# Weight sums on ScalarE alone, raw quarters in two rooms, down weights behind the values' round trip

## The chip, the cores and the metric

One Trainium2 chip, 8 cores. All cores run the same program, each on 2 of the 16 sequences, with no traffic between cores. The metric is the device time of the slowest core in microseconds. Engines: PE (TensorE), DVE (VectorE), ACT (ScalarE), Pool (GpSimd), and SP (SyncE), which here only issues DMAs.

## The reference, cut to what matters

```python
# x (16, 64, 512), ctx (16, 1601, 512); 16 heads of 32
def xattn(q, k, v, mask, ...):       # cross attention, softmax over 1601 keys
    return softmax(where(mask == 0, -1e9, (q@w_q.T+b_q) @ (k@w_k.T+b_k).T / sqrt(32))) @ (v@w_v.T+b_v) @ w_o.T + b_o
def attn(x, ...):                    # self attention over 64 rows, rotary factors of one position
    ...
def _weight_quant(w):
    scale = 1.0 / clip(mean(abs(w)), 1e-5)
    return clip(round(w * scale), -1.0, 1.0) / scale         # ternary weights
def _act_quant(x):                   # 8-bit rows, scale by the row's largest magnitude
    ...
def ffn(x, w_gate, w_up, w_down):    # inner width 2048
    gate, up = silu(bitlinear(x, w_gate)), bitlinear(x, w_up)
    return bitlinear(gate * up, w_down)

x = x + xattn(layernorm(x), ctx, ctx, mask, ...)
x = x + attn(layernorm(x), ...)
x = x + ffn(layernorm(x), w_gate, w_up, w_down)
```

## The kernel before

**Shape of the work.** A core has 128 rows (2 sequences b of 64). For each sequence the 1601 context rows stand in four tiles c0 to c3 of 2, 4, 4 and 3 chunks of 128. PE makes keys and values from them in "fills", each one PSUM bank: 29 per sequence, 16 of keys and 13 of values (one a chunk). A fill is 12 matmuls, since weights and tiles are split into a high and a low part. ACT or DVE empties each fill (the set ON_VECTOR says which) into kT or v_sb, and a fill waits until the one three before it is emptied.

**Phases.** Cross attention runs in four phases (b, s), s being the half of the heads. The lists in PHASES write out the order by hand, and each engine walks the same list and does its own part of each entry. "scores" n is a quarter of the keys on PE; DVE then caps each of four heads (adds the mask, keeps the smallest value), and the next scores wait for these caps. "exp" i is ACT's exponential and then DVE's normalising. "turn" i is 13 PE transposes, which ACT and DVE copy to probT. "weigh" and "late" are the products with the values, for s = 0 and s = 1; a chunk's product waits until its fill is emptied, and in phase (1, 1) the first "late" waits for all four turns to be copied. "outputs" moves the products to oT.

**Weight sums.** For the ternary weights each of the three FFN matrices is read twice, in quarters of 1 MB (128 x 2048 floats). First for the sums of magnitudes: SP loads a quarter into a ring of three buffers and an engine sums it into wpart ("gate sum", "up sum", "down sum"). ACT sums with an activation of Abs; the last two down quarters are summed by DVE. "total" (DVE), then a matmul against ones (PE) and "mean" (DVE) give the scale of each matrix, wscale.

**Ternaries.** Then a quarter is loaded again (load_again), into one of four rooms AGAIN_AT: room 0 in tile c0, rooms 2 and 3 in tile c1, room 1 in the first part of kT. Pool scales it and adds MAGIC (pool_ternary, in the order (matrix, quarter) of TERNARY), ACT or DVE subtracts MAGIC, which rounds (ROUNDED_ON_ACT says which), and DVE clips to -1..1 ("ternary" n in the lists). A room is loaded again only after the quarter before in it is rounded. The rooms of a tile are free when the last fill that reads it is done (tile_used). SP issues everything in program order, so a wait of one load holds all behind it.

**Projection weights.** aw_v, aw_k and aw_q of the self attention are split like the others: the high part on ACT (act_aw_high), the low part on DVE for v and q and on Pool for k. aw_v_hi is laid over room 0 and aw_k_hi over room 1. "value weights" near the end of phase (1, 1) is the split of aw_v, on ACT ahead of fill 57, the last one.

**The tail.** Output projection of the cross attention (x16 matmuls of L487), h, turned rows, products for v, k and q, v_row written to DRAM and read back in another order as v2 (L1226, L1231), scores, softmax, products, output projection (again L487), third normalisation, quantisation to 8 bits, gate and up (L589), gating, quantisation and down (L605). Before the change ACT issues the loads of the down quarters for their second reading ahead of sqrt 1, in act_tail. pe_warm are matmuls without use, placed into PE's waits.

## Time and profile before

| | |
|---|---|
| median of 3 runs | 294.73 us (292.97 to 311.97) |
| the profiled execution | 294.91 us, span 292.8 us |
| spans of the eight cores | 284.1 to 292.8 us, the slowest is core 2 |
| busy on core 2: PE, DVE, ACT, Pool | 272.9, 169.4, 143.1, 37.9 us |
| granted clock of PE, mean of core 2 | 0.937 |
| DMA | 43.95 MB, mean 150 GB/s |

Busy time is from the profiler; the span is first to last instruction of one core. The granted clock is in parts of the full 2.4 GHz, so 0.5 is the lower level, 1.2 GHz. The profiled execution is one of its own, beside the three runs. The timelines show each instruction or merged run of instructions with its start.

### The profile page before, as it was taken

To read this page: it belongs to the slowest core of one execution; us is meant where nothing else is said; L and a number is where in the kernel's file an instruction comes from. 1 tells how busy PE (TensorE), PEld (TensorE's weight loads), DVE (VectorE), ACT (ScalarE), POOL (GpSimd) and SP (SyncE) were. 2 spreads that over 40 slices of the span, in tenths; PEclk is the share of its full clock that TensorE was granted. 3 is DMA by queue.
4 is the path that set the end of the run, shared out by engine and by line. 5 is a ranking of instruction groups with operands and counts; after the bars stand their busy time and mean duration, and the time that the engine had idled before them with its cause. 6 is when DMAs were issued, how large, how long until landed. Compare 5 with 4: busy or idle time off the path is not lost.

```text
span 292.8 us, 5728 instructions; the slowest of 8 cores (284.1 to 292.8 us)
## 1 busy us (share of the span) xinstructions
PE 272.9 (93%) x2421; PEld 206.4 (70%) x2421; DVE 169.4 (58%) x361; ACT 143.1 (49%) x181; POOL 37.9 (13%) x36
## 2 busy tenths in 40 slices
PE   6899999999999999899999979999999389869996
PEld 2788976798666888777788836788876278546345
DVE  1366556762538551605764575656355738895783
ACT  3457293983125664303688800567343336337431
POOL 1020000000000000000000020200555075620010
PEclk9998898999999999999989986999988879998999
DMA  5999993002012041209963431206999898820001
GB/s 121 244 287 257 350 291 131 0 3 72 2 43 103 0 146 24 69 17 280 319 252 143 151 138 22 123 0 198 287 298 378 280 276 274 350 38 0 2 0 36
DMA packets 14856, 43.95 MB, mean 150 GB/s; under 512 B 3824, under 2 KB 7664, under 8 KB 10864
## 3 DMA queue, kind: packets, MB, share of 16 engines
q1 hardware_dynamic: 14256, 39.41, 42.9%
q10 hardware_dynamic: 576, 4.19, 4.0%
q8 instruction: 19, 0.31, 0.4%
q14 instruction: 5, 0.04, 0.0%
HBM read 43.07 MB, written 0.52 MB: 149 GB/s over the span
## 4 chain that ended last, share of the span: by engine, by line
PE 46%; issue 23%; DVE 12%; DMA 8%; SPq 4%; ACT 3%; POOL 3%; DVEq 0%; POOLq 0%; ACTq 0%
PE PS L350 10%; PE PS L351 8%; PE PS L355 8%; DMA aw_v<-in_aw_v 5%; PE PS L417 4%; DMA c_raw<-in_ctx 3%; PE PS L402 3%; PE PS L589 2%; PE PS L441 2%; PE PS L487 2%; SPq L1153 2%; PE PS L460 1%; POOL kT L1133 1%; POOL again L1133 1%; DVE tern_up L985 1%
## 5 line engine op out<-in xcount | busy, mean ns | idle before, releaser
L350 PE MATMUL PS<-c_hi,wk_hi 128*128 128x512 f32 (+2 forms) x128 | 48.8, 387 | 2.3 <-ACT c_hi L692 1.5
L351 PE MATMUL PS<-c_hi,wk_lo 128*128 128x512 f32 (+2 forms) x128 | 46.0, 365 | 0.0
L350 PE MATMUL PS<-wv_hi,c_hi 128*128 128x512 f32 (+1 forms) x104 | 44.8, 431 | 0.0
L351 PE MATMUL PS<-wv_hi,c_lo 128*128 128x512 f32 (+1 forms) x104 | 42.5, 409 | 0.0
L355 PE MATMUL PS<-c_lo,wk_hi 128*128 128x512 f32 (+2 forms) x128 | 35.9, 364 | 0.0
L350 PEld LDWEIGHTS PS<-c_hi,wk_hi 128*128 128x128 f32 x128 | 26.5, 207 | 12.0 <-issue 4.3
L831 DVE CUSTOM_DVE_ANT_0 prob<-PS,nmask,nmax 128x402 f32<-128x402 f32 x48 | 27.7, 633 | 11.6 <-PE PS L402 11.5
L355 PE MATMUL PS<-wv_lo,c_hi 128*128 128x512 f32 (+1 forms) x104 | 33.6, 405 | 0.0
L634 ACT ACTIVATE v_sb<-PS 128x512 f32<-128x512 f32 (+1 forms) x20 | 11.9, 595 | 42.5 <-PE PS L355 42.4
L351 PEld LDWEIGHTS PS<-c_hi,wk_lo 128*128 128x128 f32 x128 | 26.8, 210 | 2.4
L706 ACT ACTIVATE prob<-prob,nmax 128x1608 f32<-128x1608 f32 x16 | 26.1, 1631 | 2.7 <-DVE nmax L831 2.7
L350 PEld LDWEIGHTS PS<-wv_hi,c_hi 128*128 128x128 f32 (+1 forms) x104 | 20.0, 192 | 10.5 <-ACT v_sb L634 2.5
L355 PEld LDWEIGHTS PS<-c_lo,wk_hi 128*128 128x128 f32 x128 | 24.5, 207 | 2.8
L417 PE MATMUL PS<-ident,prob 128*128 128x128 f32 (+1 forms) x208 | 25.7, 275 | 0.2 <-issue 0.2
L417 PEld LDWEIGHTS PS<-ident,prob 128*128 128x128 f32 (+1 forms) x208 | 23.4, 140 | 2.4 <-issue 0.4
L355 PEld LDWEIGHTS PS<-wv_lo,c_hi 128*128 128x128 f32 (+1 forms) x104 | 20.0, 193 | 5.4
L1133 POOL TENSOR_SCALAR kT<-kT,wscale 128x2048 f32<-128x2048 f32 x2 | 4.0, 1986 | 152.3 <-DMA kT<-in_w_gate 152.3
L351 PEld LDWEIGHTS PS<-wv_hi,c_lo 128*128 128x128 f32 (+1 forms) x104 | 20.1, 193 | 4.1
L807 DVE TENSOR_TENSOR c_lo<-c_raw,c_hi 128x1024 fp32r<-128x1024 f32 (+2 forms) x16 | 15.6, 994 | 12.0 <-ACT c_hi L692 11.7
L662 ACT ACTIVATE kT<-PS,bk_col 128x512 f32<-128x512 f32 (+2 forms) x24 | 13.7, 578 | 17.4 <-PE PS L355 17.4
L681 ACT ACTIVATE probT<-PS 128x1024 f32<-128x1024 f32 x16 | 16.4, 1027 | 11.0 <-PE PS L417 10.8
L441 PE MATMUL PS<-probT,v_sb 128*32 128x64 f32 (+1 forms) x832 | 15.4, 229 | 5.4 <-ACT v_sb L634 4.7
(195 smaller groups left out, 396.6 us busy)
## 6 DMA issues: line engine op xcount, KB each, us to landing
c_raw<-in_ctx SPq DMA_DIRECT2D x8, 512.0 KB, 6.2
gate_in<-in_w_gate SPq DMA_DIRECT2D x4, 1024.0 KB, 19.4
up_in<-in_w_up SPq DMA_DIRECT2D x4, 1024.0 KB, 9.6
up_in<-in_w_down SPq DMA_DIRECT2D x4, 1024.0 KB, 6.5
again<-in_w_up SPq DMA_DIRECT2D x4, 1024.0 KB, 10.8
down_in<-in_w_down ACTq DMA_DIRECT2D x4, 1024.0 KB, 10.9
kT<-in_w_gate SPq DMA_DIRECT2D x2, 1024.0 KB, 8.0
again<-in_w_gate SPq DMA_DIRECT2D x2, 1024.0 KB, 7.9
```

Source lines behind the costliest of these rows:

```text
L350: pe.matmul(psum, lh, rh, start=(half == 0 and i == 0), stop=False)
L351: pe.matmul(psum, ll, rh, start=False, stop=False)
L355: last = pe.matmul(psum, lh, rl, start=False, stop=(half == 1 and i == n - 1))
L417: mm = pe.transpose(PS[0:keys.stop - keys.start, c // 4, c % 4 * P:(c % 4 + 1) * P], prob[s][i][:, keys], ident[:, :])
L441: mm = pe.matmul(dst[DK * i:DK * i + DK, :], v_sb[0:m, c, head:head + DK], probT[s][i][0:m, c, h * S:(h + 1) * S], start=(c == 0 and not ( ...
L634: return eng.activation(dst, src, ACT.Copy)
L662: ins = eng.activation(dst, src, ACT.Identity, bias=bk_col[:, i:i + 1])
L681: ins = eng.activation(dst[:, 0:8, :].rearrange("p c n -> p (c n)"), PS[:, 0:2, :].rearrange("p j n -> p (j n)"), ACT.Copy)
L706: act.activation(prob[s][i][:, 0:S2W], prob[s][i][:, 0:S2W], ACT.Exp, scale=-1.0, bias=nmax[:, i, SB - 1:SB], accum_out=rsum[:, i:i + 1]). ...
L807: dve.tensor_tensor(lo, raw, hi.bitcast(F32), ALU.subtract).then_inc(ready, 1)
L831: dve.tensor_tensor_reduce(prob[s][i][:, keys], PS[:, i, 0:SW], nmask[:, keys], 1.0, nmax[:, i, n - 1:n] if n else BIG, ALU.add, ALU.min, ...
L1133: pool.tensor_scalar(raw, raw, wscale[:, i:i + 1], MAGIC, ALU.mult, ALU.add).then_inc(w_scaled, 1)
```

## The change

Ten edits: (1) all sums of the down weights on ACT; the loads of the last two go through the first 2048 floats a partition of kT ("late", one semaphore) instead of the ring. (2) These two sums stand in phase (1, 1), and total 1, total 2 and mean 2 stand later. (3) Gate and up quarters use rooms 0 and 1 by turns, and rooms 2 and 3 for (1,0) and (1,1); room 1 is now the same part of kT. (4) ACT rounds (0,0), ahead of exponential 0 of phase (1, 1), (1,1), (1,3), (2,1) and (2,3); "round" n in the lists is ACT's rounding, "ternary" n is DVE's part. (5) All ternaries of gate and up are done in phase (1, 1). (6) SP's order of reloads is new. (7) aw_v_lo is made on Pool. (8) The down quarters are loaded by SP behind the reads of v2. (9) Pool's addition of bias o waits for the turned queries. (10) The ternaries of the down weights stand at other places of the tail.

```diff
-AGAIN_AT = ((1, 0, 1, 2), (3, 0, 2, 3))
+AGAIN_AT = ((0, 1, 0, 1), (2, 3, 0, 1))
-ROUNDED_ON_ACT = {(0, 1), (0, 3), (1, 1), (1, 3), (2, 0), (2, 2), (2, 3)}
+ROUNDED_ON_ACT = {(0, 0), (1, 1), (1, 3), (2, 1), (2, 3)}
+IN_RING = QUARTERS + 2
-SUMMED_ON_ACT = 2
...
     (1, 0):
-             ("fill", 42), ("turn", 2), ("down sum", 1), ("fill", 43), ("turn", 3), ("down sum", 2), ("fill", 44),
-             ("down sum", 3)],
+             ("fill", 42), ("turn", 2), ("down sum", 1), ("fill", 43), ("turn", 3), ("fill", 44)],
-    (1, 1): [("total", 1), ("scores", 0), ("fill", 45), ("mean", 1), ("scores", 1), ("fill", 46), ("total", 2), ("scores", 2),
-             ("fill", 47), ("mean", 2), ("scores", 3), ("exp", 0), ("fill", 48), ("exp", 1), ("fill", 49), ("turn", 0),
-             ("exp", 2), ("ternary", 0), ("fill", 50), ("turn", 1), ("exp", 3), ("weigh", (0, 4)), ("ternary", 1), ("fill", 51),
-             ("turn", 2), ("ternary", 2), ("fill", 52), ("turn", 3), ("ternary", 3), ("root table", 0), ("fill", 53),
-             ("weigh", (4, 7)), ("ternary", 4), ("fill", 54), ("late", (0, 4)), ("ternary", 5), ("centre rows", 0),
-             ("fill", 55), ("weigh", (7, 10)), ("late", (4, 5)), ("centre", 0), ("fill", 56), ("value weights", 0),
+    (1, 1): [("scores", 0), ("total", 1), ("down sum", 2), ("fill", 45), ("mean", 1), ("scores", 1), ("fill", 46),
+             ("down sum", 3), ("scores", 2), ("fill", 47), ("scores", 3), ("round", 0), ("exp", 0), ("fill", 48), ("exp", 1),
+             ("total", 2), ("fill", 49), ("turn", 0), ("exp", 2), ("mean", 2), ("ternary", 0), ("ternary", 1), ("fill", 50), ("turn", 1),
+             ("exp", 3), ("weigh", (0, 4)), ("ternary", 2), ("fill", 51), ("turn", 2), ("ternary", 3), ("fill", 52),
+             ("turn", 3), ("root table", 0), ("fill", 53), ("round", 5), ("ternary", 4), ("ternary", 5), ("weigh", (4, 7)), ("fill", 54),
+             ("ternary", 6), ("late", (0, 4)), ("centre rows", 0), ("round", 7), ("fill", 55), ("ternary", 7), ("weigh", (7, 10)),
+             ("late", (4, 5)), ("centre", 0), ("fill", 56), ("value weights", 0), ("late", (5, 9)), ("fill", 57),
...
+            if n >= IN_RING:
+                return key_room[:, 0:FF], raw_loaded["late"][0], 16 * (n - IN_RING + 1)
...
-                    act_aw_high(act, "v", (1, 1))
+                    act_aw_high(act, "v", (1, 2))
...
         def act_tail(act):
-            act_aw_high(act, "k", (0, 2))
+            act_aw_high(act, "k", (1, 3))
...
-            for q in range(QUARTERS):
-                act.dma_start(down_in[q][:, :], w_down[:, q * FF:(q + 1) * FF]).then_inc(raw_loaded["down"][q], 16)
             act_sqrt(act, 1)
             act_table(act, 0, ACT.Exp)
-            act_round(act, 1, 3)
-            act_round(act, 2, 0)
...
             act_table(act, 3, ACT.Sqrt)
-            act_round(act, 2, 2)
-            act_round(act, 2, 3)
+            act_round(act, 2, 1)
...
             act_table(act, 4, ACT.Silu)
+            act_round(act, 2, 3)
...
@@ dve_cap, n == 0 of phase (1, 1)
-                dve.wait_ge(wpart_ready, 2 * QUARTERS + SUMMED_ON_ACT)
-                dve.wait_ge(wpart_added, QUARTERS - SUMMED_ON_ACT)
+                dve.wait_ge(wpart_ready, QUARTERS + IN_RING)
...
@@ dve_tail
-            for n in range(6, 9):
-                dve_ternary(dve, *TERNARY[n])
...
-            for n in range(9, 11):
-                dve_ternary(dve, *TERNARY[n])
+            for q in range(2):
+                dve_ternary(dve, 2, q)
...
-            dve_ternary(dve, 2, 3)
+            for q in range(2, QUARTERS):
+                dve_ternary(dve, 2, q)
...
@@ sync
-                if n >= RING:
+                if RING <= n < IN_RING:
                     sp.wait_ge(wpart_ready, QUARTERS + n - RING + 1)
+                elif n == IN_RING:
+                    sp.wait_ge(qk_done, 16 * (2 * B - 1))
+                elif n > IN_RING:
+                    sp.wait_ge(wpart_ready, QUARTERS + n)
...
-            sp.wait_ge(qk_done, 16 * (2 * B - 1))
+            tile_used(0)
             load_again(0, 0)
-            tile_used(0)
+            sp.wait_ge(wpart_ready, 3 * QUARTERS)
             load_again(0, 1)
             load_again(0, 2)
             tile_used(1)
-            load_again(0, 3)
             load_again(1, 0)
             load_again(1, 1)
+            load_again(0, 3)
+            load_again(1, 2)
+            load_again(1, 3)
             sp.wait_ge(capped, 16 * 2 * B)
             load_bias("v", ab_v)
             load_bias("q", ab_q)
-            load_again(1, 2)
-            load_again(1, 3)
             tile_used(2)
...
@@ sync, behind the reads of v2
+            for q in range(QUARTERS):
+                sp.dma_start(down_in[q][:, :], w_down[:, q * FF:(q + 1) * FF]).then_inc(raw_loaded["down"][q], 16)
...
@@ gpsimd
-            pool.wait_ge(aw_hi_ready["k"], 1)
...
+            for name in ("v", "k"):
+                pool.wait_ge(aw_hi_ready[name], 1)
...
             pool.wait_ge(ln_ready[1], 2)
+            pool.wait_ge(qk_turned, 3)
```

## Rows read from the trace of the kernel before

**Rows 1.** Spans and mean granted clock by core.

```profile
core 2: 292.8 us, clock 0.937
```

**Rows 2.** DVE's timeline, core 2: start, us, instruction, idle before and its end.

```profile
169.52 2.27 DVE L972 TENSOR_REDUCE wpart<-up_in 128x1 f32<-128x2048 f32 x1
...
188.40 1.06 DVE L840 TENSOR_SCALAR prob<-prob,rinv 128x1608 f32<-128x1608 f32 x1
...
206.85 1.23 DVE L985 TENSOR_SCALAR tern_gate<-kT 128x2048 bf16<-128x2048 f32 x1 [3.32 <-POOL kT L1133]
...
208.73 0.68 DVE L685 COPY probT<-PS 128x512 f32<-128x512 f32 x1
...
249.00 1.56 DVE L1035 TENSOR_TENSOR k_row<-k_row,gain 128x512 f32<-128x512 f32 x1
...
256.97 2.73 DVE L985 TENSOR_SCALAR tern_up<-again 128x2048 bf16<-128x2048 f32 x1
...
261.55 0.20 DVE L1059 RECIPROCAL rl<-PS 128x8 f32<-128x8 f32 x1
...
276.58 0.75 DVE L1095 SCALAR_TENSOR_TENSOR gated<-PS,dq_up,gated 128x512 f32<-128x512 f32 x1 [1.51 <-ACT gated L793]
277.37 0.69 DVE L1098 TENSOR_REDUCE peaks<-gated 128x1 f32<-128x512 f32 x1
...
281.65 0.75 DVE L1095 SCALAR_TENSOR_TENSOR gated<-PS,dq_up,gated 128x512 f32<-128x512 f32 x1 [0.26 <-PE PS L589]
```

**Rows 3.** Busy by engine, granted clock, DMA share, GB/s, one stretch, core 2.

```profile
174.10:180.80 6.70, 6.66 (x28) 4.17 (x28) 2.48 (x9) 0.00 (x0) 0.45 (x1) 0.53 0.00 0
```

**Rows 4.** PE's timeline, core 2.

```profile
174.14 1.65 PE L402 MATMUL PS<-kT,qT 32*64 32x402 f32 x16 [1.85 <-DVE nmax L831]
...
191.38 1.58 PE L417 MATMUL PS<-ident,prob 128*128 128x128 f32 x13
...
195.59 1.58 PE L417 MATMUL PS<-ident,prob 128*128 128x128 f32 x13
...
213.61 1.26 PE L441 MATMUL PS<-probT,v_sb 128*32 128x64 f32 x64
...
233.00 1.08 PE L441 MATMUL PS<-probT,v_sb 65*32 65x64 f32 x32 [4.66 <-ACT v_sb L634]
235.14 5.34 PE L487 MATMUL PS<-aw_xo,oT 128*128 128x256 f32 x16 [1.05 <-DVE oT L847]
...
260.07 1.14 PE L561 MATMUL PS<-v,pT 64*64 64x33 f32 x64 [1.64 <-DMA v<-v_scratch]
```

**Rows 5.** ACT's timeline, core 2.

```profile
186.44 1.64 ACT L706 ACTIVATE prob<-prob,nmax 128x1608 f32<-128x1608 f32 x1 [1.03 <-DVE nmax L831]
...
230.56 1.91 ACT L692 ACTIVATE aw_v_hi<-aw_v 128x2048 fp32r<-128x2048 f32 x1 [7.12 <-DMA aw_v<-in_aw_v]
```

**Rows 6.** PE's timeline, core 0, the two projections.

```profile
228.65 6.20 PE L487 MATMUL PS<-aw_xo,oT 128*128 128x256 f32 x16 [1.35 <-DVE oT L847]
...
257.76 3.69 PE L487 MATMUL PS<-aw_o,oT 128*128 128x256 f32 x16
```

**Rows 7.** SP's timeline, core 2.

```profile
180.95 0.33 SPq L1188 DMA_DIRECT2D again<-in_w_gate  x1
198.09 0.33 SPq L1188 DMA_DIRECT2D kT<-in_w_gate  x1
```

**Rows 8.** Pool's timeline, core 2.

```profile
185.86 1.97 POOL L1133 TENSOR_SCALAR again<-again,wscale 128x2048 f32<-128x2048 f32 x1 [11.31 <-DMA again<-in_w_gate]
...
212.72 1.98 POOL L1133 TENSOR_SCALAR again<-again,wscale 128x2048 f32<-128x2048 f32 x1 [1.29 <-DMA again<-in_w_up]
...
247.31 2.71 POOL L1133 TENSOR_SCALAR down_in<-down_in,wscale 128x2048 f32<-128x2048 f32 x1 [1.98 <-DMA down_in<-in_w_down]
```

**Rows 9.** DMA issues of the page: count, KB each, median us to landing.

```profile
v_scratch<-v_row SPq DMA_DIRECT2D x1, 256.0 KB, 8.9
...
out_rows<-x_res SPq DMA_DIRECT2D x2, 128.0 KB, 1.7
```

More of the change, by code:

```diff
@@ L234, in build @@
         tern_gate = Area(wk_at, c_at[0]).put("tern_gate", [P, FFN_W], BF16)
[L235 to L236 removed]
+        key_room = kT[:, :, :].rearrange("p g n -> p (g n)")
+        tern_up = key_room[:, FF:FF + FFN_W // 2].bitcast(BF16)
         late = Area(c_at[1], c_at[2])
[L238 to L239 removed]
+        again_at = (c_at[0], kT_at)
+        again = [Area(c_at[0], c_at[1]).put("again0", [P, FF]), None,
                  late.put("again2", [P, FF]), late.put("again3", [P, FF])]
@@ L303, in build @@
         raw_loaded = {n: [sem(f"{n}_loaded{i}") for i in range(k)]
-                      for n, k in (("gate", RING), ("summed", RING), ("again", QUARTERS), ("down", QUARTERS))}
+                      for n, k in (("gate", RING), ("summed", RING), ("late", 1), ("again", QUARTERS), ("down", QUARTERS))}
         wpart_ready, wsum_ready, wsummed, wmean_ready, wscale_ready = (
@@ L626, in again_before @@
         def again_before(i, q):
-            order = [(w, n) for w in range(2) for n in range(QUARTERS)]
-            return [(w, n) for w, n in order[:order.index((i, q))] if AGAIN_AT[w][n] == AGAIN_AT[i][q]]
+            before = TERNARY[:TERNARY.index((i, q))]
+            return [(w, n) for w, n in before if AGAIN_AT[w][n] == AGAIN_AT[i][q]]
         def copy(name, eng, dst, src):
@@ L731, in act_phase @@
                     act_sum(act, 1, n, *summed(n))
-                elif what == "down sum" and n < SUMMED_ON_ACT:
+                elif what == "down sum":
                     act_sum(act, 2, n, *summed(QUARTERS + n))
-                elif what == "ternary":
+                elif what == "round":
                     act_round(act, *TERNARY[n])
@@ L738, in act_phase @@
                 elif what == "value weights":
-                    act_aw_high(act, "v", (1, 1))
+                    act_aw_high(act, "v", (1, 2))
         def act_round(act, i, q):
-            if ROUNDER[TERNARY.index((i, q))] == "act":
-                if i == 1:
-                    act.wait_ge(w_rounded["dve"], rounded(0, 2)[1])
-                act.wait_ge(w_scaled, TERNARY.index((i, q)) + 1)
-                act.activation(tern(i, q), raw_quarter(i, q), ACT.Copy, bias=-MAGIC).then_inc(w_rounded["act"], 1)
+            if (i, q) == (0, 0):
+                act.wait_ge(filled, AT["k", B - 1, TILES - 1, G - 1] + 1)
+            act.wait_ge(w_scaled, TERNARY.index((i, q)) + 1)
+            act.activation(tern(i, q), raw_quarter(i, q), ACT.Copy, bias=-MAGIC).then_inc(w_rounded["act"], 1)
         def act_aw_high(act, name, last_raw):
@@ L890, in dve_phase @@
                     dve_ternary(dve, *TERNARY[n])
-                elif what == "down sum" and n >= SUMMED_ON_ACT:
-                    dve_sum(dve, n)
-                elif what == "value weights":
-                    dve_aw_low(dve, "v")
                 elif what == "centre rows":
@@ L962, in dve_total @@
         def dve_total(dve, i):
-            dve.wait_ge(wpart_ready, QUARTERS * (i + 1) if i < 2 else 2 * QUARTERS + SUMMED_ON_ACT)
-            if i == 2:
-                dve.wait_ge(wpart_added, QUARTERS - SUMMED_ON_ACT)
+            dve.wait_ge(wpart_ready, QUARTERS * (i + 1))
             dve.tensor_reduce(wsum[:, i:i + 1], wpart[:, i, :], AX.X, ALU.add).then_inc(wsum_ready, 1)
-        def dve_sum(dve, q):
-            raw, loaded, count = summed(QUARTERS + q)
-            dve.wait_ge(loaded, count)
-            dve.tensor_reduce(wpart[:, 2, q:q + 1], raw, AX.X, ALU.add, apply_absolute_value=True).then_inc(wpart_added, 1)
         def dve_ternary(dve, i, q):
@@ L1260, in _ @@
             pool.tensor_tensor(x_res[:, :], x_res[:, :], bias_xo[:, :], ALU.add).then_inc(xo_added, 1)
-            for i in range(2):
-                for q in range(QUARTERS):
-                    pool_ternary(pool, i, q)
-            pool.wait_ge(aw_hi_ready["k"], 1)
-            for k in range(KC):
-                ins = pool.tensor_tensor(aw_lo["k"][:, k, :], aw["k"][:, k, :], aw_hi["k"][:, k, :].bitcast(F32), ALU.subtract)
-            ins.then_inc(aw_lo_ready["k"], 1)
+            for i, q in TERNARY[:2 * QUARTERS]:
+                pool_ternary(pool, i, q)
+            for name in ("v", "k"):
+                pool.wait_ge(aw_hi_ready[name], 1)
+                for k in range(KC):
+                    ins = pool.tensor_tensor(aw_lo[name][:, k, :], aw[name][:, k, :], aw_hi[name][:, k, :].bitcast(F32),
+                                             ALU.subtract)
+                ins.then_inc(aw_lo_ready[name], 1)
             pool.wait_ge(pv_done, 2 * G)
```

13 lines of the change are left out of this document (3 added, 10 removed).

## The prediction

> **What bounds the kernel now.** I read the spans of the cores first, then the chain of work that ended last, then the timelines of each engine from 165 us to the end, where all edits lie. The span is that of core 2, 292.8 us [rows 1]. TensorE (PE) is busy nearly all of it, so I looked for the places where it is not busy or runs slowly, and for what ended each.
>
> (a) At 172 us. VectorE (DVE) does two of the down sums, 2.27 us each (the second is shown), ahead of the first caps of phase (1,1) [rows 2]. The scores of slice 1 wait for these caps: PE stands 1.85 us, and in the stretch behind it the granted clock is 0.53 for 6.7 us, about the lower level [rows 3, 4]. Price of the half clock: 6.7 x 0.47 = 3.15 us.
>
> (b) At 228 us. ScalarE (ACT) reaches "value weights" before it empties fill 57 and waits 7.12 us for aw_v [rows 5]. PE waits 4.66 us for that fill, and the projection behind it takes 5.34 us; the other projection of 16 matmuls of the same shape takes 3.69 us on core 0 [rows 4, 6]. Why aw_v is late: its transfer stands behind the raw quarters. The first transfer of that queue is issued at 198.09, once a room is free, and the third has landed at 212.72, which is 14.6 us later [rows 7, 8].
>
> (c) At 259 us. The values' write to DRAM takes 8.9 us to land, with 4 MB of down weights in flight beside it, and only then are its reads issued; an output of half that size lands in 1.7 us [rows 9]. PE waits 1.64 us for the reads [rows 4].
>
> **The change, part by part.** Times are those of core 2 in the profile; a minus is a gain.
>
> 1. The two DVE sums go. They held DVE 4.5 us, more than PE's wait, so without them the caps are done before PE asks; total 1, now behind the caps, is a few tenths: **-1.85 and -3.15 = -5.0**. The sums go to ACT: quarter 2 just before fill 45 and quarter 3 behind fill 46, where ACT has nothing but fills to empty. Each is an activation over 128x2048, 1.91 us as in the row of aw_v_hi [rows 5]. Their loads go through the free half of the keys; I cost them at nothing, since the second is issued at about 170, is wanted when fill 46 is done, and a lone transfer took 4.9 us (issued 180.95, scaled from 185.86) [rows 7, 8]. If the cover were gone, fill 47 would be emptied late and SP's next load with it.
>
> 2. A new wait. Before the first exponential of phase (1,1), ACT now rounds quarter (0,0). That quarter is still issued when fill 46 is done, T = 180.95 in the trace, lands at T+4.9, is scaled in 1.97 and rounded in 1.91: T+8.8 [rows 5, 7, 8]. Queued behind it on ACT are exponential 0, the emptying of fill 48 and exponential 1. From the start of exponential 0 to the end of its normalising is 189.46 - 186.44 = 3.0 us [rows 2, 5], so turn 0 may start at T+11.8 plus hand-overs, about T+12.2. PE is there at 191.38 - 180.95 = T+10.4 [rows 4]: it stands 1.8 us. Then total 2 stands behind normalising 1, which comes about 2.4 us (an exponential of 1.64 and an emptying) after normalising 0, while PE asks for mean 2 right behind turn 0: about 1.0 us more. **+2.8**. Does the clock fall again? Bounds: 0 (the two pauses are parted by the transposes) and 3.15 (the pause of 1.85 us did it before [rows 3]). I take **+2.0**, nearer the row.
>
> 3. The quarters alternate between two rooms. By part 2's times (0,0) and (0,1) are in by about 185 us and (0,2) by 192, in stretches when the queue stood idle. Left behind fill 50's end (195.6, where turn 1 starts [rows 4]) are seven of 1 MB and two biases up to aw_v, where eight and two stood behind 198.09. (0,3) is issued third there, behind (1,0) and (1,1). With the 14.6 us of the third transfer it lands at 210.2; Pool's 1.97, DVE's rounding and clip (208.73 - 206.85 = 1.9) and its copy of turn 3 (0.68) end at 214.8, and PE wants that copy at 213.61 [rows 2, 4, 8]. Landing a microsecond sooner hides it: **0 to +1.2, taken +0.5**. SP queues the reload (1,3) behind that rounding and xo and v behind (1,3). The ten transfers took 230.56 - 198.09 = 32.5 us, 3.8 for each MB; at that rate aw_v lands at 226 to 228 instead of 230.5. ACT splits it in 1.91 and empties fill 57 by 229 to 230.5; PE is ready at 233.00 - 4.66 = 228.3. So the stall of 4.66 becomes 0.7 to 2.1, taken 1.0: **-3.7**. The projection behind it runs at full clock: 3.69 for 5.34, **-1.65** (core 0 has 6.20 there, so others get more [rows 6]). Late after that is nothing of DMA: aw_v_lo moves from DVE to Pool and aw_k_lo stands behind it there. Pool's tensor-tensor work is not fast: I take 5 us for each, 10 together from 228.5, while PE, behind the last weighing, the outputs, the projection, the turns and the values' product, asks for aw_k_lo no sooner than 10 us on. If it were late, each microsecond would count.
>
> 4. Down weights behind the round trip. The write then has an empty queue: bounds 1.7 and 8.9, taken 2.5 us by the output's row. The four reads are issued about 6 us sooner, so PE waits for the copies of the turned exponentials instead, 1.6 sooner. DVE no longer has ternaries between the softmax and the divisions: the first took 2.73, and the first reciprocal came at 261.55, some 0.8 after half of PE's products, which began at 260.07 and last 1.14 [rows 2, 4]. **-2.3** in all. The multiplication of k_row by the gain took 1.56 us from 249.00 on, while Pool's scaling lasted from 247.31 to 250.02 [rows 2, 8]; Pool is idle there now, and 1.02 of it goes: **-1.0**. Pool's own bias addition waits for the turned queries; its reader is the addition behind the output projection, so it costs nothing.
>
> The Trainium skill, "SBUF — State Buffer", section "SBUF: two separate sides", says that DVE and GpSimd share a pair of ports as a lock: who starts first holds it for a whole instruction. The trace agrees: 250.02 is 1.02 us after the multiplication began, and 1.56 less that is 0.54. By the rule the same lock would cost once or twice 1.97 us, less what has passed, where Pool now scales down quarters.
>
> 5. That is the other side of part 4. The down weights are issued some 10 us later against the work around them (behind the reads, no longer ahead of the write), so Pool scales the last one or two beside the third normalisation and the first quantisation of DVE. Bounds 0 and 1.97 each; the nearest row is the rounding that took 2.73 where another takes 1.23 [rows 2]. One partly hit: **+0.8**.
>
> 6. ACT now rounds (2,3) behind the table load for SiLU and before gate tile 0: the first product on DVE starts 1.9 later (276.58 to 278.4). Until the last it catches up: tiles come every (281.65 - 276.58)/3 = 1.69 by PE, and DVE needs 0.75 + 0.69 and a hand-over, 1.47 [rows 2]. 1.8 - 3 x 0.22 = **+1.1**. The DVE work on (2,2) hides behind ACT's.
>
> **Sum:** -5.0 + 2.8 + 2.0 + 0.5 - 3.7 - 1.65 - 2.3 - 1.0 + 0.8 + 1.1 = -6.45. The profiled execution took 294.91 us, 2.1 more than its span and 0.2 from the median of 294.73. 294.9 - 6.45 = 288.5. Since core 0 gains 0.9 more in the projection than core 2 and the slowest core may be another, I go to **288.0 us**.
>
> **Rivals.**
> - *The clock stays up and the hand-overs are short.* For it: the transposes between the pauses. Against it: (a). Part 2 costs 1 less and no clock: 288.0 - 3.0 = 285.0.
> - *The change doesn't do what it says: aw_v is still what ends the wait.* If the reloads stay chained through rounding and land as late relative to PE as before, the stall of 4.66 and the slow projection stay: 288.0 + 3.7 + 1.65 = 293.3. For it: (1,3), xo and v still stand behind a rounding. Against it: 1 MB fewer and a start 2.5 us sooner.
> - *Slower: DVE is held at the rounding of (0,3).* Place: just ahead of its copy of turn 3, for which the late weighing waits. It decides from a landing of (0,3) about 3 us later than I took; at 5 us later PE stands 5 more, the clock falls again (3.15), and the last weighing's stall returns (3.7): 288.0 + 11.9 = 299.9. For it: (0,3) is third in a queue whose third took 14.6 us. Against it: that queue was longer.
> - *The tail.* PE idles about 1.5 us before the last transposes instead of 0.4; if the clock falls there, 3.15 at most: 291.2.
>
> **How the numbers follow.** Forecast 0.50 (286 to 290), clock stays up 0.20, aw_v as late 0.15, DVE held 0.08, tail 0.07. A measurement of this kernel can tell about 2%, which is 5.9 us: faster is below 288.8. Two thirds of the forecast's case and all of the first rival: 0.53. Within 2%: a third of the forecast's, the aw_v case, most of the tail: 0.37. Slower: 0.10. The range goes from 284, under the first rival by the bounds of parts 3 and 5, to 293.5, over aw_v's case; it leaves out the slower rival and some of the edges.
>
> **What the new profile would show.** Right: no idle PE before scores 1 of phase (1,1) and no half clock behind it; a pause of 1.5 to 2 before turn 0; under 2 before the last weighing; the write of the values landed in about 2.5; PE's products with the values following ACT's copies; DVE's first gated product waiting for ACT. Wrong: exponential 0 not held by the rounding, a long PE pause at the late weighing or for aw_k_lo, or the old wait for aw_v.

## The result: no gain, 294.13 us beside 292.74 us

| | median | runs |
|---|---|---|
| kernel before | 292.74 us | 20 |
| changed kernel | 294.13 us | 20 |
| ratio | 1.0054 | 95% interval 1.0031 to 1.0077 |

The forecast was 288.0 us with a range of 284.0 to 293.5. The changed kernel is a hair slower than before. Its profiled execution took 294.55 us, and the slowest core is again core 2. Its spans lie from 280.5 to 292.5 us: three cores are under 283 us and four over 288, so the waits that the slow cores have and the fast ones don't are the ones to look at.

The page's first group of lines for core 2 (engine, busy us, instructions) has PE busy 8 us less than before, though the span is the same. PE's work didn't shrink; it ran at a higher granted clock (0.965 in the mean, 0.937 before), and what that gave stands as 8 us more of idle time.

```profile
PE 264.8 (91%) x2420; PEld 199.6 (68%) x2421; DVE 170.7 (58%) x360; ACT 143.3 (49%) x183; POOL 45.7 (16%) x40
```

PE's timeline after, core 2 (start, us, instruction, idle before and its end). Each bracket is a pause.

```profile
161.77 1.61 PE L416 MATMUL PS<-ident,prob 128*128 128x128 f32 x13 [0.19 <-issue]
...
169.06 0.93 PE L401 MATMUL PS<-kT,qT 32*64 32x402 f32 x16
...
187.77 3.04 PE L416 MATMUL PS<-ident,prob 128*128 128x128 f32 x13 [4.27 <-DVE prob L836]
...
214.98 1.10 PE L440 MATMUL PS<-probT,v_sb 128*32 128x64 f32 x64 [2.18 <-issue]
...
220.66 0.65 PE L440 MATMUL PS<-probT,v_sb 128*32 128x64 f32 x32 [1.01 <-DVE v_sb L636]
...
228.17 1.77 PE L440 MATMUL PS<-probT,v_sb 128*32 128x64 f32 x112
233.81 5.38 PE L486 MATMUL PS<-aw_xo,oT 128*128 128x256 f32 x16 [3.87 <-DVE oT L843]
...
258.96 3.69 PE L486 MATMUL PS<-aw_o,oT 128*128 128x256 f32 x16 [0.15 <-ACT oT L774]
...
271.49 0.49 PE L579 MATMUL PS<-ident_b,hq 128*128 128x128 bf16 x4 [4.09 <-DVE hq L1064]
```

The granted clock and the busy time of the engines in four stretches, same core (columns as in [rows 3]):

```profile
165.00:184.00 19.00, 18.50 (x128) 12.28 (x126) 10.66 (x37) 6.93 (x8) 1.97 (x1) 1.00 0.48 166
188.00:192.00 4.00, 4.00 (x18) 3.77 (x18) 1.92 (x4) 1.32 (x3) 1.97 (x1) 0.50 0.01 4
234.00:238.00 4.00, 4.00 (x12) 3.21 (x12) 1.09 (x4) 1.91 (x1) 0.54 (x1) 0.57 1.01 413
270.00:274.00 4.00, 2.29 (x9) 1.03 (x11) 3.64 (x11) 2.67 (x5) 0.00 (x0) 0.75 0.00 0
```

The pause at 172 us and the half clock behind it are gone, as forecast: 1.00 in the first stretch. But turn 0 now waits 4.27 us and runs at 0.50, and behind the new pause of 3.87 us the projection runs at 0.57. The two executions reach turn 3 of phase (1,0), the last step ahead of all edits, at different times; PE's line and DVE's of v_row in the kernel before, core 2:

```profile
164.41 1.61 PE L417 MATMUL PS<-ident,prob 128*128 128x128 f32 x13 [0.19 <-issue]
```

```profile
245.22 0.75 DVE L1017 SCALAR_TENSOR_TENSOR v_row<-PS,root,bias_v 128x512 f32<-128x512 f32 x1 [0.28 <-PE PS L498]
```

Counted from that turn (164.41 before, 161.77 after), the other times of before from [rows 1, 2, 4] and, for the second output projection and the quantised rows, 263.55 and 273.65:

| start of | before | after | lead | forecast lead |
|---|---|---|---|---|
| scores 1 of phase (1,1) | 9.73 | 7.29 | 2.4 | 1.85 |
| turn 0 | 26.97 | 26.00 | 1.0 | 3.2 |
| output projection | 70.73 | 72.04 | -1.3 | 3.4 |
| v_row on DVE | 80.81 | 82.17 | -1.4 | 5.0 |
| second output projection | 99.14 | 97.19 | 2.0 | 8.3 |
| transposes of the quantised rows | 109.24 | 109.72 | -0.5 | 7.5 |
| end of the span | 128.4 | 130.7 | -2.3 | 6.4 |

The spans agree only because this execution came to that turn 2.6 us sooner, and no edit lies ahead of it: from 134 to 154 us the granted clock of core 2 is 0.90 in the kernel before, with stretches at 0.81, neither of the two levels, and 1.00 in the changed kernel. That alone is 2.0 us. The pages have a row for PE's clock with one digit for each fortieth of the span, where 0.81 is an 8 if it fills most of its fortieth; first before, then after:

```profile
PEclk9998898999999999999989986999988879998999
```

```profile
PEclk9699999999999999999999999779999979999799
```

All eight cores of that one execution had 0.81 for 8 us or more ahead of 50 us, and cores 0 to 3 had it again from 212 to 224 us, with PE busy all the time. The 49 other executions of the kernel before that the ratios below use, on four chips, took 290.7 to 295.3 us, at a granted clock of 0.963 to 0.978 in the mean of the cores, where this one has 0.947. So the prediction was read from an execution with an unusually low clock, and leads against it look better than they are: 2.3 us of the stretch from turn 0 to the projection is 12 us at 0.81 that the changed kernel didn't have.

The way from v_row to the second projection gives the 3.3 us forecast for part 4. All other stretches fall short: 2.2 us by turn 0, 2.5 from there to the projection, 1.7 in the projection, 1.7 and 0.7 in the tail. The pause before turn 0 took more (4.27 us) than the half clock that is gone behind scores 1 had cost on this core (6.71 us from scores 1 to scores 2 before, 3.84 now). These lines say who kept PE waiting; Pool, then DVE, then ACT:

```profile
208.54 1.98 POOL L1113 TENSOR_SCALAR kT<-kT,wscale 128x2048 f32<-128x2048 f32 x1 [17.65 <-DMA kT<-in_w_gate]
...
227.45 5.34 POOL L1254 TENSOR_TENSOR aw_v_lo<-aw_v,aw_v_hi 128x512 fp32r<-128x512 f32 x4 [5.69 <-ACT aw_v_hi L693]
...
260.43 1.99 POOL L1113 TENSOR_SCALAR down_in<-down_in,wscale 128x2048 f32<-128x2048 f32 x1 [1.84 <-DMA down_in<-in_w_down]
```

```profile
185.81 1.90 DVE L836 TENSOR_SCALAR prob<-prob,rinv 128x1608 f32<-128x1608 f32 x1
...
228.80 4.67 DVE L863 TENSOR_SCALAR aw_xo<-aw_xo,wo_mean 128x512 f32<-128x512 f32 x4
233.39 0.85 DVE L843 TENSOR_SCALAR oT<-PS,bv_col 128x64 f32<-128x64 f32 x4
...
243.94 0.75 DVE L998 SCALAR_TENSOR_TENSOR v_row<-PS,root,bias_v 128x512 f32<-128x512 f32 x1 [0.69 <-PE PS L497]
...
264.39 1.73 DVE L963 TENSOR_SCALAR tern_down<-tern_down 128x2048 bf16<-128x2048 bf16 x1 [3.81 <-ACT tern_down L748]
266.04 0.41 DVE L915 TENSOR_TENSOR x_res<-PS,x_res 128x256 f32<-128x256 f32 x1
```

```profile
225.45 1.92 ACT L693 ACTIVATE aw_v_hi<-aw_v 128x2048 fp32r<-128x2048 f32 x1 [0.52 <-DMA aw_v<-in_aw_v]
...
262.45 1.91 ACT L748 ACTIVATE tern_down<-down_in 128x2048 bf16<-128x2048 f32 x1 [1.65 <-POOL down_in L1113]
```

The old wait for aw_v is gone: ACT splits it at 225.45, and PE makes the last weighing (228.17) without a pause. But Pool makes aw_v_lo from 227.45 to 232.8, and DVE's centring beside it, four steps that took 1.67 us before, takes 4.67. The outputs stand behind the centring. In the tail the projection is done at 262.65, but its addition on DVE starts at 266.04: ahead of it in DVE's program stands the clip of (2,1), which waits for ACT's rounding, and that for Pool's scaling of a quarter that comes late.

### The profile page after: what moved, and what is told of

Its sections match the earlier page's. It is cut to its first block, busy times and chain, and to the rows that moved or that the text cites. A ratio compares the mean times of both kernels' runs of the same rounds, so it can differ in the third digit from the quotient of the medians.

```text
span 292.5 us, 5729 instructions; the slowest of 8 cores (280.5 to 292.5 us)
## 1 busy us (share of the span) xinstructions
PE 264.8 (91%) x2420; PEld 199.6 (68%) x2421; DVE 170.7 (58%) x360; ACT 143.3 (49%) x183; POOL 45.7 (16%) x40
## 4 chain that ended last, share of the span: by engine, by line
PE 43%; issue 26%; DVE 14%; DMA 5%; POOL 5%; SPq 4%; ACT 1%; POOLq 0%; DVEq 0%
PE PS L349 9%; PE PS L350 8%; PE PS L354 8%; DMA wk_raw<-in_xw_k 5%; PE PS L416 4%; PE PS L588 3%; PE PS L401 3%; PE PS L440 2%; PE PS L486 2%; SPq L1133 2%; DVE aw_xo L863 2%; DVE kT L966 2%; SPq L1122 1%; POOL down_in L1113 1%; POOL kT L1113 1%
## 5 line engine op out<-in xcount | busy, mean ns | idle before, releaser
L349 PE MATMUL PS<-c_hi,wk_hi 128*128 128x512 f32 (+2 forms) x128 | 46.8, 372 | 2.9 <-ACT c_hi L693 2.6
L350 PE MATMUL PS<-c_hi,wk_lo 128*128 128x512 f32 (+2 forms) x128 | 44.5, 354 | 0.0
L349 PE MATMUL PS<-wv_hi,c_hi 128*128 128x512 f32 (+1 forms) x104 | 43.8, 421 | 0.0
L1113 POOL TENSOR_SCALAR again<-again,wscale 128x2048 f32<-128x2048 f32 x5 | 12.3, 2476 | 145.1 <-DMA again<-in_w_gate 145.1
L354 PE MATMUL PS<-c_lo,wk_hi 128*128 128x512 f32 (+2 forms) x128 | 34.5, 352 | 0.0
L349 PEld LDWEIGHTS PS<-c_hi,wk_hi 128*128 128x128 f32 x128 | 25.2, 197 | 11.6 <-issue 4.3
L416 PE MATMUL PS<-ident,prob 128*128 128x128 f32 (+1 forms) x208 | 26.8, 282 | 4.5 <-DVE prob L836 4.3
L350 PEld LDWEIGHTS PS<-c_hi,wk_lo 128*128 128x128 f32 x128 | 25.3, 198 | 2.3
L354 PEld LDWEIGHTS PS<-c_lo,wk_hi 128*128 128x128 f32 x128 | 23.3, 197 | 2.9
L471 PE MATMUL PS<-ones 128*128 128x512 bf16 x69 | 19.0, 421 | 1.0 <-POOL ones L1226 1.0
```

Of the source, the lines that this page charges most:

```text
L349: pe.matmul(psum, lh, rh, start=(half == 0 and i == 0), stop=False)
L350: pe.matmul(psum, ll, rh, start=False, stop=False)
L354: last = pe.matmul(psum, lh, rl, start=False, stop=(half == 1 and i == n - 1))
L416: mm = pe.transpose(PS[0:keys.stop - keys.start, c // 4, c % 4 * P:(c % 4 + 1) * P], prob[s][i][:, keys], ident[:, :])
L471: pe.matmul(PS[:, bank, :].rearrange("p (a n) -> p a n", a=2), halves[:, 0:P], halves.unsqueeze(1).to_broadcast([P, 2, 2 * P]), start=True ...
L1113: pool.tensor_scalar(raw, raw, wscale[:, i:i + 1], MAGIC, ALU.mult, ALU.add).then_inc(w_scaled, 1)
```

## The experiments

Three theories. **Queue**: each new pause comes from one step placed ahead of a critical one on the same engine; moving the step gives the time back. **Port**: DVE is slow wherever Pool works beside it, so moving Pool's work gives it back. **Transfer**: what counts is in which order the 1 MB quarters land. "Against the change" is (ratio - 1.0054) x 292; all ratios are to the kernel before on the same chip. The intervals are 0.7 to 1.4 us to each side, 2.0 for e4 and 2.5 for e10, so differences of 1 us are not told apart. Only e5 and e12 are faster than before by more than 2% over their whole interval.

| kernel | ratio, 95% interval | against the change |
|---|---|---|
| e1 low parts on Pool behind the centring | 0.9973 (0.9939 to 1.0008) | -2.4 us |
| e2 round (0,0) behind exponential 1 | 1.0032 (1.0000 to 1.0063) | -0.6 |
| e3 clip of (2,1) behind the quantisation | 0.9965 (0.9923 to 1.0007) | -2.6 |
| e4 quarter (0,3) loaded first | 0.9848 (0.9781 to 0.9915) | -6.0 |
| e5 all four | 0.9763 (0.9740 to 0.9786) | -8.5 |
| e6 down loads on ACT again | 1.0143 (1.0104 to 1.0181) | +2.6 |
| e7 e4 and e2 | 0.9880 (0.9833 to 0.9927) | -5.1 |
| e8 e4, e1 and e3 | 0.9795 (0.9764 to 0.9826) | -7.6 |
| e9 kernel before, all sums on ACT | 1.0079 (1.0036 to 1.0123) | (+2.3 against before) |
| e10 e5, Pool held in the tail | 0.9742 (0.9656 to 0.9828) | -9.1 |
| e11 aw_v_lo on DVE again | 0.9966 (0.9930 to 1.0002) | -2.6 |
| e12 e10, gating ahead of the ternaries | 0.9700 (0.9652 to 0.9748) | -10.3 |

**e1**

```diff
             for name in ("v", "k"):
+                pool.wait_ge(wo_centred, 2 + KC)     # once, ahead of "v"
                 pool.wait_ge(aw_hi_ready[name], 1)
```

> The changed kernel with one wait more: GpSimd begins the low part of aw_v only when VectorE has centred aw_xo. Port theory (VectorE's centring is blocked by GpSimd's subtraction): the four centring instructions take 1.7 us instead of 4.67, TensorE's pause before the output projection falls from 3.9 to about 1.2 us, the projection runs at full clock (3.7 for 5.4), and the kernel is 3 to 4 us faster than the changed one (294.1), since aw_k_lo comes later and takes 1 back: about 290.8. Transfer theory (the waits only stand in for late transfers, the next one takes over): within 1 us of the changed kernel, 293 to 295.

The centring is back at 1.7 us and the projection at full clock (DVE and PE, core 5, the slowest):

```profile
227.75 1.68 DVE L863 TENSOR_SCALAR aw_xo<-aw_xo,wo_mean 128x512 f32<-128x512 f32 x4
```

```profile
229.76 3.69 PE L486 MATMUL PS<-aw_xo,oT 128*128 128x256 f32 x16 [0.30 <-DVE oT L843]
238.06 2.07 PE L497 MATMUL PS<-aw_v_hi,hT_hi 128*128 128x512 f32 x4 [2.86 <-ACT hT_hi L635]
```

The port theory holds for this pause: Pool's wait is the only edit. Expected were 3 to 4 us, 2.4 came. Not all of it is kept: the products for v now wait 2.86 us, since ACT has the split of aw_k, which waits for its landing, ahead of the copy of hT_hi. The pause had hidden that.

**e2**

```diff
-... ("scores", 3), ("round", 0), ("exp", 0), ("fill", 48), ("exp", 1), ("total", 2), ("fill", 49), ("turn", 0), ...
+... ("scores", 3), ("exp", 0), ("fill", 48), ("exp", 1), ("total", 2), ("fill", 49), ("round", 0), ("turn", 0), ...
```

> The changed kernel with ScalarE's rounding of (0,0) behind exponentials 0 and 1 and fill 49 instead of ahead of exponential 0. Order theory (the rounding holds the exponentials, turn 0 stands and the clock falls): the pause of 4.3 us before turn 0 goes, no half clock behind it, 5 to 7 us faster than the changed kernel: about 288. Transfer theory: the same time comes back at the late weighing or at aw_v, since the queue of the quarters ends when it did: 293 or more.

PE of core 0, the slowest: no pause before turn 0 is left but 1.05 us for the sum, and 4.75 us before the late weighing, where core 2 of the changed kernel has 2.18 and core 0 has 0.25.

```profile
185.50 0.38 PE L480 MATMUL PS<-wsum,ones 128*128 128x1 f32 x2 [1.05 <-DVE wsum L956]
...
211.82 1.93 PE L440 MATMUL PS<-probT,v_sb 128*32 128x64 f32 x64 [4.75 <-issue]
```

PE came earlier to a turn 3 whose copy stands on DVE behind the ternary of (0,3), and that behind a landing. The pause moved there.

**e3** takes `dve_ternary(2, 1)` from before the third normalisation to behind the copy of the quantised rows.

> The changed kernel with VectorE's clip of down quarter 1 moved from ahead of the residual addition to behind the quantisation. Order theory: the addition follows the output projection at once (3.3 us sooner), TensorE no longer stands 4 us before the turns of hq and its clock stays up: 3.5 to 4.5 us faster than the changed kernel, about 290. Rival (GpSimd's scalings of the last two down quarters block VectorE there through the ports): the chain from the addition to hq takes 7 to 9 us instead of 5.1 and at most 1.5 us is gained.

The pause before the quantised rows falls to 1.54 us on the slowest core, and 2.6 us are won, more than the rival's 1.5 and less than the 3.5 to 4.5 of the queue theory. Both are at work: the clip no longer holds the addition, but from the addition to the transposes it is now 7.0 us (262.19 to 269.17), where core 2 of the changed kernel has 5.5. DVE's line of the same core shows what is next: a step over a single column, 0.22 us in the changed kernel (269.34), takes 1.35 while Pool scales from 265.27 to 267.25.

```profile
265.89 1.35 DVE L926 SCALAR_TENSOR_TENSOR root<-root,root,root 128x1 f32<-128x1 f32 x1
```

**e4**

```diff
+            load_again(0, 3)
             load_again(1, 0)
             load_again(1, 1)
-            load_again(0, 3)
```

> The changed kernel with the reload of gate quarter 3 issued ahead of up quarters 0 and 1. Order theory (its place in the queue holds VectorE and through it the copy of turn 3): it lands some 6 us sooner, the pause before the late weighing (2.2 us on core 2, up to 4.5 on others) goes: 2 to 3 us faster than the changed kernel, about 291.5. Port theory: VectorE's ternaries stay twice as long beside GpSimd's scalings, so the pause of 1.0 us for fill 54 stays or grows, and less than 1 us is gained.

This alone gives 6 us (the interval says 4 to 8), twice what was expected. PE (core 3, the slowest) has no pause at the late weighing, and the projection runs at full clock although Pool still makes aw_v_lo at that time. Pool's lines say how. Pool scales (0,3) ahead of (1,0), (1,1) and (1,2). In the changed kernel it was issued behind the first two of them, and once it had landed Pool scaled the three others without a break in 8.37 us (2.79 each), beside DVE's ternaries; now each is scaled as it lands, 2.0 to 2.2 us. The centring has moved up to 224.03 and is hit for 1 us of its 2.69, not 3. The transfers behind it moved too: (1,3), whose room waits until (0,3) is rounded, is issued at 204.77, where core 2 of the changed kernel issues it at 211.80, and ACT begins the split of aw_v at 223.16, not 225.45.

```profile
201.51 1.97 POOL L1113 TENSOR_SCALAR kT<-kT,wscale 128x2048 f32<-128x2048 f32 x1 [11.43 <-DMA kT<-in_w_gate]
205.41 2.00 POOL L1113 TENSOR_SCALAR again<-again,wscale 128x2048 f32<-128x2048 f32 x1 [1.93 <-DMA again<-in_w_up]
...
225.16 5.13 POOL L1254 TENSOR_TENSOR aw_v_lo<-aw_v,aw_v_hi 128x512 fp32r<-128x512 f32 x4 [6.23 <-ACT aw_v_hi L693]
```

```profile
186.12 3.04 PE L416 MATMUL PS<-ident,prob 128*128 128x128 f32 x13 [2.99 <-DVE prob L836]
...
225.60 0.65 PE L440 MATMUL PS<-probT,v_sb 65*32 65x64 f32 x32 [1.05 <-ACT v_sb L635]
227.05 3.69 PE L486 MATMUL PS<-aw_xo,oT 128*128 128x256 f32 x16 [0.80 <-DVE oT L843]
```

**e5, e7, e8**: the edits above, combined.

> The four edits before in one kernel: quarter (0,3) loaded first of its queue, ACT's rounding of (0,0) behind the first two exponentials, Pool's low parts of the weights behind DVE's centring, DVE's clip of (2,1) behind the quantisation. The changed kernel stands at about 293.8 us on this scale. Each wait is its own (queue theory): the gains of the single edits add, -5.0 -2.1 -2.1 and for the pause before turn 0 with its half clock another -2 to -3, so 282 to 284 us, no pause of PE over 1.5 us between 185 and 275 us. The waits share one cause further down, the arrival of the weights (transfer theory): the second and third edits only move PE forward into the wait for aw_v or aw_k, the time stays at that of the first edit with one other, 286.5 to 288.5 us, and PE shows a pause of 3 us or more that ends by a DMA or by what hangs on one.

> Quarter (0,3) loaded first and ACT's rounding of (0,0) behind exponential 1. The second edit alone took away the pause before turn 0 but gave back all but 0.5 us. If it was given back because PE then came earlier to a late weighing whose turn 3 hung on the landing of (0,3) (transfer theory), the gain shows now: 288.8 - 2.5 to -3.5 = 285.5 to 286.5 us. If moving the rounding costs by itself (total 2, the emptying of fills behind it, the reloads chained to it), the time stays at 288.8 us or is longer.

> (0,3) first, Pool's low parts behind the centring, the clip of (2,1) behind the quantisation; ACT's rounding of (0,0) stays ahead of exponential 0. Gains add: 288.8 - 2.1 - 2.1 = 284.6 us. If the low parts held back make aw_v_lo or aw_k_lo late for a PE that is now ahead (a wait for a wait), 286.5 to 288 us with a pause of PE before the products for v or k of 2 us or more.

The four single gains add to 11.6 us, together they give 8.5 (284.92 us, between the two expectations). e8 leaves e2 out and has 7.6 of the 11.0 us of its three. With 2 us of noise on e4's part an overlap is likely and not certain; that it lies with e1 and e4, which both relieve the centring, is my reading and not tested. My reading of e2 fell with e7: with (0,3) in time the rounding's new place should have given 2.5 to 3.5 us, and it gave nothing (-5.1 beside -6.0, intervals overlapping), and 0.9 between e8 and e5, whose intervals overlap as well. In e7 the lead went to the tail: PE (core 0, the slowest) pauses 5.20 us there.

```profile
264.08 0.61 PE L579 MATMUL PS<-ident_b,hq 128*128 128x128 bf16 x4 [5.20 <-DVE hq L1064]
```

So turn 0's pause of 4.27 us is the largest of core 2's trace, and moving the rounding that makes it was worth 0.6 us, nothing and 0.9 us in three pairs of kernels, each within its noise.

**e6** issues the loads of the down quarters on ACT ahead of sqrt 1 again.

> Undoes part 4 alone: ACT issues the loads of the down quarters ahead of sqrt 1, ahead of the write of the values, as in the kernel before; the ternaries of the down weights stay where the change has them. Gain and giving back are both real (my reading of the traces): the write of v_row takes 8 to 9 us again instead of 2.3, the way from v_row to the output projection is about 3 us longer, but Pool's scalings end sooner, DVE's clip of (2,1) is not held by ACT's late rounding, and the pause of 3 to 4 us before the transposes of the quantised rows falls to about 1.5: 293.8 +-1 us. The prediction's sum (the round trip was worth 3.3 and its price 0.8): 296.3 us. The tail's loss has nothing to do with when the down weights come: 297 us and the pause before those transposes still 3 us or more.

Slower by 2.6 us than the change, as the prediction's sum has it (3.3 less 0.8). My later reading, that the gain was given back in full, is wrong in its total, though one step of it came: the pause before the quantised rows is 1.41 us here, on core 2, for 4.09. ACT's queue, core 2:

```profile
239.49 5.26 ACTq L762 DMA_DIRECT2D down_in<-in_w_down  x4
244.80 0.20 ACT L717 ACTIVATE root<-root 128x1 f32<-128x1 f32 x1 [3.68 <-issue]
```

There is more in it than the round trip (8.1 us for the write beside 2.3). Issuing four loads took ACT's queue 5.26 us, and the root of the normalisation stood 3.68 us behind them; v_row waited for it. In the kernel before the same issues had taken 2.7 us beside the split of aw_q, and the root didn't wait for them. So e6 is not the kernel before in this place, and its 2.6 us not a clean price of part 4.

**e9** is the kernel before with `SUMMED_ON_ACT = 4`: the two sums go to ACT and stay in their places.

> The kernel before with part 1 of the change alone: the last two down sums go from DVE to ACT at the places where they stand, everything else as before. ACT has 4.2 us idle there (167.5 to 171.7) and a sum takes it 1.9. The prediction's term for part 1 (the pause of 1.85 us and the half clock behind it, 3.15) holds and is handed on, because the room whose end starts the transfers comes free by PE's own progress: ratio 0.983, 5 us under before. Rival: the gain is eaten by the next wait, for aw_v before the last weighing (4.66 us before), since the transfers can't land sooner: ratio 0.995 to 1.00 and that wait 7 us or more long. Second rival, which I hold half likely: only part is handed on, ratio 0.99, and the stall before the last weighing 6 to 7 us.

No gain, 2.3 us slower. PE, core 1, the slowest:

```profile
170.77 0.94 PE L402 MATMUL PS<-kT,qT 32*64 32x402 f32 x16 [1.81 <-DVE nmax L830]
...
226.41 1.08 PE L441 MATMUL PS<-probT,v_sb 65*32 65x64 f32 x32 [4.70 <-ACT v_sb L634]
```

The first caps still wait for all sums here, now for two in a row on ACT, so the pause of 1.8 us stays on all eight cores. In the change they no longer wait for the last two, so e9 is no test of part 1's -5.0. The clock behind the pause is 1.00 on core 1, and PE starts the last weighing at 226.41. On core 1 of the kernel before that was 231.00, 2.3 us of it owed to an earlier start. The wait for aw_v is no shorter, 4.70 beside 3.64. And in the tail the granted clock is low on this core, 0.76 from 250 to 270 us where before had 0.99:

```profile
250.00:270.00 20.00, 17.58 (x143) 10.45 (x135) 16.48 (x35) 9.05 (x14) 4.82 (x2) 0.76 0.22 67
```

The second output projection took 5.50 us there, not 3.69. This is the 0.81 of the kernel before again: cores 0 and 1 are granted 0.81 and 0.79 from 236 to 286 us, and from 264 to 276 us it is 0.81 in every slice of 2 us on core 1, with PE busy throughout (the page's row for core 1 below). The longest pause of PE from 250 to 270 us is 1.99 us. Cores 2 to 7 have 0.92 to 0.99 from 250 to 270, and the kernel before had 0.81 elsewhere. So the tail of this trace doesn't show the edit's work, and why the ten executions of e9 are 2.3 us slower stays open.

```profile
PEclk9999999999999999999999999999998688868888
```

**e11** gives aw_v_lo back to DVE, behind the centring: part 7 alone undone.

> The changed kernel with part 7 alone undone: aw_v_lo is made by DVE behind the centring again, Pool makes aw_k_lo only. Port theory: the centring's four steps go from 4.67 to 1.7 us, but DVE then has 2.28 for the low part itself ahead of the outputs, so the pause before the output projection falls by only 0.7 us: ratio 1.003 beside 1.005, where Pool held behind the centring gave 0.997. If the 4.67 us are not Pool's doing, the centring stays at 4.7, the outputs come 2.3 us later and the ratio is 1.012 or more.

I expected 0.7 us and got 2.6. DVE, core 4, the slowest, centring and low part, 3.97 us together, less than the centring alone beside Pool:

```profile
227.63 1.68 DVE L863 TENSOR_SCALAR aw_xo<-aw_xo,wo_mean 128x512 f32<-128x512 f32 x4
229.22 2.29 DVE L804 TENSOR_TENSOR aw_v_lo<-aw_v,aw_v_hi 128x2048 fp32r<-128x2048 f32 x1
```

What I had left out is the clock, whose 1.7 us on this projection make up the rest. The pause before the projection is 0.9 to 1.7 us on seven cores and 0.3 on the eighth, and all eight run it in 3.69 us; in the changed kernel six cores paused 2.6 to 3.9 and took 5.2 to 6.7.

**e10, e12**: e5, and Pool scales down quarters 2 and 3 only once the quantised rows are turned and copied. In e10 ACT's rounding of (2,3) stands behind the second gate tile and DVE's part behind its copies of gqT; e12 has ACT round (2,2) too, and DVE's parts of both behind gated products.

> The four edits together (284.9 us beside 291.95 of before, ratio 0.976), and Pool's scalings of the down quarters 2 and 3 wait until the transposed quantised rows are copied; ACT rounds (2,3) behind the second gate tile and DVE clips it behind its copies of gqT. In the four-edit kernel the third normalisation's first step (128x512, f32) took 2.09 us while Pool scaled, and a step over 128x1 took 1.37. Port theory: both go back to 0.69 and about 0.2, PE waits 2.5 us less before the transposes of the quantised rows, the first gated product is 2 to 2.7 us sooner: ratio 0.967 to 0.970. Queue theory alone (the time of these steps is their own): they stay as long and the ratio stays at 0.976; if the held scalings make the ternaries late for the down projection, it rises to 0.98 with a pause of PE before that projection.

> The kernel before this (four edits, Pool's scalings of down quarters 2 and 3 behind the copies of the quantised rows) showed both terms: the third normalisation's first step back at 0.48 us and PE's pause before the quantised rows down from 2.5 to 0.6, but the first gated product only 6.7 us after those transposes, where it was 4.7, since DVE waits for Pool with the ternary of (2,2) ahead of it. Here ACT rounds (2,2) and (2,3) behind gate tiles 1 and 2, and DVE clips them behind the third gated product and behind gq. Queue theory: the 2 us won stay won and the first gated product comes about 3 us after the transposes: ratio 0.965 to 0.970 where the four edits gave 0.976. Port theory: Pool now scales beside the gated products on DVE and holds them up to 2 us each time: the ratio stays at 0.974 to 0.977.

In e10 the pause before the quantised rows fell from 2.7 to 0.6 us, and the third normalisation's first step took 0.48 us on all eight cores, where e5 has 2.09 with Pool beside it on its slowest, core 5. But the first gated product stood behind the ternary of (2,2), which now waits for Pool, and the ratio didn't move by more than its interval. e12 takes that ternary out of the way, and has the lowest time of all, 283.33 us beside 291.92, though its interval overlaps those of e5 and e10. First e5's core 5, then e12's core 1:

```profile
255.73 2.09 DVE L1046 TENSOR_SCALAR h<-x_res,mv 128x512 f32<-128x512 f32 x1
```

```profile
260.01 0.48 PE L579 MATMUL PS<-ident_b,hq 128*128 128x128 bf16 x4 [0.68 <-DVE hq L1064]
```

```profile
262.93 0.75 DVE L1074 SCALAR_TENSOR_TENSOR gated<-PS,dq_up,gated 128x512 f32<-128x512 f32 x1 [1.51 <-ACT gated L789]
```

## Why the prediction was wrong

Step by step, as the prediction numbers its parts:

1. *Part 1, -5.0.* Right in the trace of the change (no pause, clock 1.00), but read off the core that had lost most. PE stood 1.85 us at this place on all eight cores of the kernel before; from scores 1 to scores 2 it then took 3.85 us on cores 0 and 5, 5.3 to 5.4 on five cores and 6.71 on core 2. So the clock's part was 2.9 us on core 2, 1.5 on five and nothing on two. No run tests the term by itself.
2. *Part 2, +2.8 and +2.0.* The pause before turn 0 was 4.27 us, not 1.8. Pool could scale (0,0) 7.0 us after its issue, not 4.9; (0,1) had been issued 1.6 us behind it. And DVE's normalising took 1.90 for 1.06 beside Pool's scaling of (0,1) from 184.89 to 186.87. The clock fell (0.50), and the turn took 3.04 us for 1.58. The 1.0 us for mean 2 didn't come on core 2. But e2, e7 and e8 beside e5 show that moving the rounding is worth 0 to 0.9 us.
3. *Part 3, +0.5 for the late weighing.* **This is the step that failed by most.** It was 2.18 and 1.01 us more for fill 54 on core 2, and 4.52 and 4.28 on cores 1 and 6, with the clock low behind it (the x64 matmuls took 1.93 for 1.10). The landing of (0,3) was forecast about right (13.6 us behind fill 50's end, where I had 14.6), but what it sets off was not: a burst on Pool beside which the steps of DVE's ternaries take two to three times as long (2.21 for 1.22 us, 2.28 for 0.69). e4 undoes this order of loads and gives 6.0 us, where I had 0.5.
4. *Part 3, "late after that is nothing of DMA".* This step of part 3 failed too. aw_v came at the late end of the forecast, 63.7 us behind turn 3 of phase (1,0), where 226 to 228 is 61.6 to 63.6. But aw_v_lo on Pool was costed at nothing, with a look at who needs it (PE, 10 us on) and none at who works beside it. It made DVE's centring 3.0 us longer, and PE paused 3.87 us in place of 1.05 and ran the projection at the lower clock as before, so the 1.65 us didn't come. e1 and e11 price it at 2.4 and 2.6 us. I had written down the very rule in part 4, from the multiplication by the gain, and applied it to the down quarters alone.
5. *Part 4, -2.3 and -1.0.* Right: the write landed in 2.3 us, the multiplication took 0.69, the stretch is 3.3 us shorter. e6 agrees in its total, with the reserve told there.
6. *Part 5, +0.8.* The stretch from the second projection to the transposes grew by 2.4 us. I had looked for Pool beside the quantisation; it was the clip of (2,1), which the diff puts ahead of the normalisation and behind a rounding on ACT. e3: 2.6 us. The edit was in the diff and I gave it no step.
7. *Part 6, +1.1.* It was 1.9. The first product came 1.8 us later, as forecast, but PE's eight runs of matmuls for gate and up, the first at a clock of 0.75, took 8.1 us for 7.1, and the lost time was hardly caught up.
8. *The base.* The sum was taken from 294.9 us, with the median of three runs beside it. The median of twenty is 292.74, and the profiled execution had the low clock told above. From 292.74 the sum gives 286.3, so it missed by 7.8 us, not by the 6.1 between 288.0 and 294.13.

Of the rivals, "DVE is held at the rounding of (0,3)" named the right place: on core 2 with a pause of 3.2 us for its 5 and no clock lost there, on cores 1 and 6 nearly in full; its last part, the old wait for aw_v, didn't return. "aw_v as late" has nearly the measured time with a mechanism that didn't occur. e5 stands at 0.976 of before and 288.0 is 0.977 of 294.9, but that is luck: e5 gets there with four edits more and from another base, and doesn't bear out the terms of the sum.

The Trainium skill, "SBUF — State Buffer", section "SBUF: two separate sides", says that the lock is between a GpSimd operation and a DVE operation in a two-port mode or with two inputs in SBUF. The traces agree with both halves: steps with one 16- or 32-bit input were held (the centring 4.67 us for 1.67), so was the root step with two inputs over one column (1.35 for 0.22), while the gated product, which reads one input from PSUM, took 0.75 in e12 with Pool at work from 260.92 to 265.21.

Open stay the time of e9 and the clock of 0.81, and how much of e4's 6.0 us is the burst, how much the earlier copy of turn 3 and how much the earlier transfers behind it; no run parts them.

## What to carry to other kernels

When work moves to Pool, list what DVE does in the same stretch, not only who reads the result: here each collision cost DVE one to three microseconds, and moving Pool's work by a few steps gave most of them back. Price an edit at the end of the chain, not where the pause is: moving what made the largest pause of the trace was worth under 1 us, one changed load order 6. Read a clock term on all cores, and the base from more than one execution: here both came from the worst core of an unusual one. And of every ternary, copy or wait that the diff moves, write down what now stands behind it on its engine.

## What was not expected of the hardware

- A step of DVE that Pool's work holds pays what is left of Pool's instruction, however short it is itself: 128x1, 0.22 us, took 1.35, ending with Pool's scaling; 128x2048 in bf16, 0.69, took 2.28 and 2.37. DVE holds Pool as well: three scalings of 1.97 took 8.37.
- Four loads of 1 MB took ACT's queue 5.26 us to issue in e6 and about 2.7 in the kernel before (core 2), so a few issues can hold an engine for microseconds.
- Beside 1.00 and 0.50 the granted clock was a steady 0.81 in two of the executions. On core 2 of the kernel before it stood from 212 to 224 us with PE busy for 12.00 of the 12 us. It comes on both cores of a pair at about the same times (0 and 1, 2 and 3, 4 and 5, 6 and 7): in that execution on all four pairs, in e9 from 236 to 286 us on cores 0 and 1 alone. The profiled execution of the changed kernel has no such stretch.
